# Moving the last quarter of an outer product from VectorE to ScalarE in the bilinear update of a graph network

## The chip, the cores and the metric

The kernel runs on one core of one Trainium2 chip. The metric is the device time of one launch in microseconds; lower is better. A core has five engines that run their own instruction queues and meet only at semaphores: TensorE (PE; its weight loads are listed apart as PEld), VectorE (DVE), ScalarE (ACT), GpSimd (POOL) and SyncE (SP).

## What is computed

Four graph-network layers update 3125 nodes with 160 features each (64 scalars, and 32 vectors of 3 components). The change concerns the node update of the second layer (layer index 1), where the aggregated messages `a0`, `a1` meet the node's own features `xs`, `xv`:

```python
u0 = jnp.einsum('nu,nv,uvw->nw', xs, a0, Wu_ss) * INV64 + jnp.einsum('nui,nvi,uvw->nw', xv, a1, Wu_vv) * (INV_SQRT3 * INV32)
u1 = jnp.einsum('nu,nvi,uvw->nwi', xs, a1, Wu_sv) * INV_SQRT2048 + jnp.einsum('nui,nv,uvw->nwi', xv, a0, Wu_vs) * INV_SQRT2048
u0 = u0 + xs @ Lu_s * INV8
```

The first term of `u0` needs, for each node, all 64 x 64 products `xs[u] * a0[v]`, and then a matrix product of these 4096 numbers with `Wu_ss`.

## The kernel before

The nodes are padded to 25 blocks of 128, one node to a partition. `x_all[:, b, :]` holds the features of block b and `conv_all[:, b, :]` the aggregated messages. After the second layer's messages are summed, all engines pass a barrier and run a loop over the 25 blocks, the bilinear stage. It has no other work beside it: it stands between two barriers. In each block:

- ScalarE (lines 784 to 797) copies 128 columns of both operands into `xs` (L787, L788), and, when TensorE has transposed these (L1015), copies the transposes to `xsT` (L791). Then come ten copies of 128x512 from PSUM to `zT` (L796), numbered q = 0 to 9, into two buffers in turn.
- TensorE (lines 994 to 1035) makes the matmuls for `u1` from `xsT` (L1022, eight of 512 columns in two passes each), and then works through ten chunks of 512 products: transpose chunk q + 1 (four transposes, L1009), wait for ScalarE's copy of chunk q, multiply it with its weights into one PSUM bank (L1033). Chunks 0 to 7 come from `zs`, two from each quarter `zs[:, p, :]`; chunks 8 and 9 come from `zv`. PE waits on `z_s` before the chunks 0, 2, 4 and 6 and on `z_v` before chunk 8.
- VectorE (`bilinear`, lines 1219 to 1262) makes the four quarters of `zs` (L1231, one instruction of 128x1024 products each, for 16 values of u and all 64 of v), then for the three components the products of `u1` from PSUM and their sum (L1238 twice, L1248), and last the sums that update `x_all` (L1253, L1258, L1260). L1258 waits for TensorE's last matmul of the block (`z_mm`). The next block's first L1231 waits for L1260 (`done`).
- GpSimd (lines 599 to 615) makes `zv`: three products of 128x1024 (L607) and two sums (L614), for the next block as soon as the last transposes of this block are done.

All of an engine's work is in the order in which it is written; what sets the order between engines is the semaphores in `bsem`. Several of them start with a credit (lines 356, 357), so that the first block's waits pass. `zT_ps` counts the transposed chunks, ten to a block, with a credit of ten.

Of the kernel before, what the change touches and what calls it, by code (L numbers as in the profile page):

```python
# [10 lines left out]
ACT = mybir.ActivationFunctionType  # L11
AX = mybir.AxisListType
ds = bass.ds
# [18 lines left out]
S, V, D = 64, 32, 160  # L32
# [9 lines left out]
NG = GSS + GVV  # L42
# [45 lines left out]
def gnn_kernel(nc, A, out):  # L88
    ctx = ExitStack()
    with ctx:  # L90
# [3 lines left out]
        def sem(name):  # L94
            return ctx.enter_context(nc.semaphore(name))
# [22 lines left out]
        x_all = sb("x_all", [P, NB, D])  # L118
# [185 lines left out]
        for l in range(4):  # L304
# [6 lines left out]
            for n, k in (("got", BT),) + ((("nodes_in", 2), ("rows_in", 2)) if l == 1 else  # L311
# [6 lines left out]
        nsem["summed"], nsem["paired"] = sem("n_summed"), sem("n_paired")  # L318
        psem = {n: sem("p_" + n) for n in ("xs", "xT_ps", "xT", "out_ps", "row", "row2", "back")}
        psem["stored"] = [sem(f"p_stored{k}") for k in range(U)]  # L320
        bsem = {n: sem("b_" + n) for n in ("ax", "axT_ps", "axT", "y_ps", "y_used", "z_s", "z_v", "zT_ps", "zT",
                                           "z_mm", "done")}
        ssem = {n: sem("s_" + n) for n in ("src_in", "src_ps", "src_out", "zero", "filled", "range_ps", "range_in", "dstf", "base_in", "base_ps",
                                           "span_in", "span_ps", "carry_in", "carry_ps")}
# [297 lines left out]
        def _(act):  # L622
# [75 lines left out]
            for l in range(LAYERS):  # L698
# [83 lines left out]
                if l == 1:  # L782
                    z = bsem
                    with act.Fori(0, NB) as b:
                        act.wait_ge(z["axT_ps"], b + 1)
                        act.sem_inc(go, 1)
                        nc.scalar.activation(xs[:, 0:1, 0:P], conv_all[:, ds(b, 1), 0:P], ACT.Copy)  # L787
                        nc.scalar.activation(xs[:, 1:2, 0:P], x_all[:, ds(b, 1), 0:P], ACT.Copy).then_inc(z["ax"], 1)  # L788
                        act.wait_ge(z["axT_ps"], b + 2)
                        act.wait_ge(z["y_ps"], b + 1)  # L790
                        nc.scalar.activation(xsT[0:S, 0, :], banks[0][0:S, 0:2 * P], ACT.Copy).then_inc(z["axT"], 1)  # L791
                        for q in range(NG):
                            n = b * NG + q
                            act.wait_ge(z["zT_ps"], n + 1 + NG)
                            act.wait_ge(z["z_mm"], n + 1)
                            nc.scalar.activation(zT[:, q % 2, :], banks[1 + q % 2][:, :], ACT.Copy)\  # L796
                                .then_inc(z["zT"], 1)
                    barrier(act, "act")
                act.wait_ge(r["func_in"], l + 1 + (l >= 2))
                nc.scalar.activation(small[:, 12, :], small[:, 11, :], ACT.Sqrt).then_inc(r["func_out"], 1)  # L800
# [6 lines left out]
        def _(pe):  # L807
# [63 lines left out]
            for l in range(LAYERS):  # L871
# [121 lines left out]
                if l == 1:  # L993
                    z = bsem

                    def transposed(b, q):

                        if q < GSS:
                            src = zs[:, q // 2, :]
                            if q % 2 == 0:  # L1000
                                pe.wait_ge(z["z_s"], b * 4 + q // 2 + 1)
                        else:
                            src = zv[:, 0, :]
                            if q % 2 == 0:
                                pe.wait_ge(z["z_v"], b * 5 + 5)
                        pe.wait_ge(z["zT"], b * NG + q + 1)
                        for c in range(4):
                            c0 = 512 * (q % 2) + P * c
                            last = tr(banks[1 + q % 2][:, P * c:P * c + P], src[:, c0:c0 + P], ident[:, :])  # L1009
                        last.then_inc(z["zT_ps"], 1)  # L1010

                    with pe.Fori(0, NB) as b:
                        pe.wait_ge(z["ax"], b + 1)
                        for h in range(2):
                            last = tr(banks[0][:, P * h:P * h + P], xs[:, h, 0:P], ident[:, :])  # L1015
                        last.then_inc(z["axT_ps"], 1)
                        pe.wait_ge(z["axT"], b + 1)
                        pe.wait_ge(z["y_used"], b + 1)
                        for c in range(4):
                            h, wt = (1, wu_sv) if c < 2 else (0, wu_vs)  # L1020
                            cols = wt[:, :].rearrange("u (r w) -> u w r", w=V)[:, 16 * (c % 2):16 * (c % 2) + 16, :]
                            last = mm(banks[4 + c][:, :], xsT[0:S, 0, P * h:P * h + P], cols, start=True, stop=True)  # L1022
                        last.then_inc(z["y_ps"], 1)
                        transposed(b, 0)
                        for q in range(NG):
                            if q + 1 < NG:
                                transposed(b, q + 1)
                            pe.wait_ge(z["zT"], b * NG + q + 1 + 2)
                            if q == 0:
                                pe.wait_ge(z["done"], b + 1)  # L1030
                            for c in range(4):
                                wt = wu_ss[:, 4 * q + c, :] if q < GSS else wu_vv[:, 4 * (q % 2) + c, :]
                                last = mm(banks[3][:, 0:S], zT[:, q % 2, P * c:P * c + P], wt,  # L1033
                                          start=(q == 0 and c == 0), stop=(q == NG - 1 and c == 3))
                            last.then_inc(z["z_mm"], 1)
                    barrier(pe, "pe")
# [6 lines left out]
        def _(dve):  # L1043
# [175 lines left out]
            def bilinear():  # L1219
# [4 lines left out]
                with dve.Fori(0, NB) as b:  # L1224
                    def cols(t, c0, n):
                        return t[:, ds(b, 1), c0:c0 + n].rearrange("p o c -> p (o c)")

                    for p in range(4):

                        dve.wait_ge(z["zT_ps"], b * NG + 2 * p + 2)  # L1230
                        v.tensor_tensor(zs[:, p, :].rearrange("p (u v) -> p u v", v=S),  # L1231
# [284 lines left out]
```

## Time and profile before

| what | us |
|---|---|
| median of three runs | 6068.0 |
| lowest and highest of them | 6064.13, 6073.07 |
| the profiled execution, its own time | 6076.16 |
| its span, first to last instruction | 6074.4 |
| of this the bilinear stage | 678.0 |
| VectorE busy in the stage | 629.5 |
| TensorE busy in the stage | 649.1 |
| ScalarE busy in the stage | 168.8 |
| GpSimd busy in the stage | 285.3 |

The profiled execution is a single one, so sums of its rows are made against its own time. Matmuls are pipelined and their ends are modelled: a TensorE that is listed as busy need not be at its peak. The granted clock is TensorE's, as a share of 2.4 GHz: 0.50 is 1.2 GHz, 1.00 is 2.4 GHz, and a number between is a mean over a stretch that had both. Where a row ends in square brackets, it tells how long the engine was idle before the instruction and which instruction ended that; "issue" there means that the profile shows nothing that it waited for.

### The profile page before, as it was taken

Reading aid. Unit: us, or ns where it says so; the run is one execution under the profiler, and the core shown is the slowest. Engines: PE = TensorE matmul, PEld = TensorE weight load, DVE = VectorE, ACT = ScalarE, POOL = GpSimd, SP = SyncE. Lnnn points to the kernel's source line nnn. Section 1 sums busy time; section 2 is a strip of 40 time slices with the busy share of each in tenths; the row PEclk is TensorE's granted clock in tenths of the full one; section 3 lists DMA queues with packets and bytes.
Section 4 is the critical chain, followed back from the end, with each engine's and each line's share of the span. In section 5 each row is a group of like instructions: output and inputs, shape, how many; then the busy total and the mean of one; then the engine's idle time right before and its main releaser. Section 6 shows DMA issues by size and latency. Waiting matters only on the chain. (4 is left out here: it accounts for less than half of the span.)

```text
span 6074.4 us, 106768 instructions
## 1 busy us (share of the span) xinstructions
PE 4632.9 (76%) x21924; PEld 2783.7 (46%) x21925; DVE 3001.8 (49%) x7144; ACT 1650.5 (27%) x5170; POOL 3920.9 (65%) x3399
## 2 busy tenths in 40 slices
PE   3888888776666666666399997777878678888885
PEld 2444434435445554544277774333333344444443
DVE  4444444334444444444499995444444344444443
ACT  1333333321111111111022222333333223333331
POOL 0777777507888888888444432777777337777771
PEclk9888888886666666666577666888888879999997
DMA  4222222325656655655300001222222212222222
GB/s 123 77 78 77 78 76 78 81 84 91 87 86 87 88 86 87 87 85 86 72 0 0 0 0 34 75 76 74 76 75 74 72 49 76 75 76 76 74 76 71
DMA packets 438835, 428.64 MB, mean 71 GB/s; under 512 B 128216, under 2 KB 368008, under 8 KB 438680
## 3 DMA queue, kind: packets, MB, share of 16 engines
q0 software_dynamic: 233856, 266.94, 23.9%
q1 hardware_dynamic: 174310, 132.91, 7.9%
q10 hardware_dynamic: 30642, 28.52, 1.5%
q14 instruction: 21, 0.17, 0.0%
q8 instruction: 6, 0.10, 0.0%
HBM read 317.16 MB, written 110.87 MB: 70 GB/s over the span
## 5 line engine op out<-in xcount | busy, mean ns | idle before, releaser
L578 POOL DMA_INDIRECT gathered<-table,idx_slot x2448 | 2324.7, 950 | 1150.4 <-issue 1116.6
L560 POOL DMA_INDIRECT copy<-gathered,idx_slot x808 | 1308.0, 1619 | 451.2 <-ACT gathered L728 233.8
L747 ACT ACTIVATE ebuf<-ps,mask_k 128x96 f32<-128x96 f32 (+1 forms) x3030 | 750.0, 339 | 1114.7 <-PE ps L897 1104.5
L904 PE MATMUL ps<-ebuf 128*128 128x448 f32 (+1 forms) x1512 | 860.4, 655 | 111.8 <-ACT ebuf L747 72.0
L1345 DVE TENSOR_TENSOR ebuf<-ps,gathered 128x256 f32<-128x256 f32 x606 | 257.2, 425 | 1291.3 <-POOLq L576 1096.2
L886 PE MATMUL ps<-w,hidT 64*128 64x192 f32 (+1 forms) x4872 | 772.5, 380 | 4.4 <-ACT hidT L703 4.4
L886 PEld LDWEIGHTS ps<-w,hidT 64*128 64x128 f32 (+1 forms) x4872 | 579.0, 209 | 371.6 <-issue 331.0
L897 PE MATMUL ps<-ebuf 128*32 128x320 f32 x4848 | 468.7, 460 | 236.6 <-DVE ebuf L1355 236.1
L1350 DVE TENSOR_TENSOR ebuf<-ps,gathered 128x384 f32<-128x384 f32 x1212 | 612.5, 546 | 0.0
L926 PE MATMUL ps<-ebuf 128*120 128x128 f32 x1616 | 342.8, 379 | 335.7 <-DVE ebuf L1291 335.6
L878 PE MATMUL ps<-attr,w 128*128 128x256 f32 (+1 forms) x1224 | 548.5, 533 | 38.8 <-DMA attr<-in_a8T 14.5
L933 PE MATMUL ps<-ebuf 120*128 120x160 f32 x1616 | 456.6, 456 | 158.2 <-ACT ebuf L722 158.2
L926 PEld LDWEIGHTS ps<-ebuf 128*120 128x120 f32 x1616 | 289.4, 264 | 466.4 <-DVE ebuf L1291 466.0
L703 ACT ACTIVATE hidT<-ps 128x256 f32<-128x256 f32 (+1 forms) x612 | 278.2, 455 | 744.2 <-PE ps L878 738.4
L933 PEld LDWEIGHTS ps<-ebuf 120*128 120x128 f32 x1616 | 383.0, 301 | 211.3 <-issue 211.3
L904 PEld LDWEIGHTS ps<-ebuf 128*128 128x128 f32 x1512 | 293.0, 219 | 403.0 <-issue 385.4
L607 POOL TENSOR_TENSOR aggT<-x_all,conv_all 128x1024 f32 x75 | 146.5, 1980 | 425.3 <-PE ps L1009 363.5
L1307 DVE TENSOR_TENSOR idx_slot<-dups,srcf 128x4 f32 x202 | 36.1, 179 | 773.0 <-POOLq L558 771.9
L728 ACT ACTIVATE gathered<-ps 128x640 f32 x202 | 142.0, 703 | 737.8 <-PE ps L937 517.6
L897 PEld LDWEIGHTS ps<-ebuf 128*32 128x32 f32 x4848 | 96.5, 109 | 534.5 <-DVE ebuf L1355 419.9
L878 PEld LDWEIGHTS ps<-attr,w 128*128 128x128 f32 (+1 forms) x1224 | 212.0, 204 | 153.4 <-issue 110.4
L796 ACT ACTIVATE ebuf<-ps 128x512 f32<-128x512 f32 x250 | 149.3, 597 | 477.6 <-PE ps L1009 477.6
(267 smaller groups left out, 5581.9 us busy)
## 6 DMA issues: line engine op xcount, KB each, us to landing
ebuf<-src_rows SPq DMA_DIRECT2D x202, 256.0 KB, 3.6
gathered<-table,idx_slot POOLq DMA_INDIRECT x2448
ebuf<-table SPq DMA_DIRECT2D x202, 75.0 KB, 2.1
copy<-gathered,idx_slot POOLq DMA_INDIRECT x808, 3.4
agg<-agg_stage ACTq DMA_DIRECT2D x50, 224.0 KB
agg_in<-agg SPq DMA_DIRECT2D x50, 224.0 KB, 2.7
table<-ebuf SPq DMA_DIRECT2D x25, 400.0 KB, 2.3
copy<-aggT ACTq DMA_DIRECT2D x8, 1040.0 KB
```

Of the source, the lines that this page charges most:

```text
L560: pool.indirect_dma_start(copies[j][:, :], bass.IndirectOffsetOnAxis(ap=idx_slot[:, s0:s0 + 1], axis=0), gathered[:, h, j, :], None, compu ...
L578: pool.indirect_dma_start(gathered[:, h, j, 0:D], None, table[l][:, :], bass.IndirectOffsetOnAxis(ap=idx_slot[:, h * BT + j:h * BT + j + 1 ...
L703: nc.scalar.activation(hidT[0:hrows[l], 0:hcols[l]], ps_hid[0:hrows[l], 0:hcols[l]], FC[l]["act"])\
L747: last = nc.scalar.activation(stage[:, a, c1:c1 + V * m].rearrange("p (m c) -> p m c", c=V), win_chunks[:, c0:c0 + step * (m - 1) + 1:step ...
L878: mm(ps_hid[0:hrows[l], 0:hcols[l]], w1[l][:, :], attr2[:, a, 0:hcols[l]], start=True, stop=True)\
L886: last = mm(ps_w[:, a, j, 0:2 * WW], hidT[r0:r0 + f, P * j % hcols[l]:P * j % hcols[l] + P], w2[l][r0:r0 + f, :], start=True, stop=True)
L897: last = mm(ps_win[32 * j:32 * j + 32, 0:MCH * V], hotk[:, a, j, :, :].rearrange("p k r -> p (k r)"), msg[:, a, j, :], start=True, stop=True)
L904: mm(ps_node[:, 0:wagg], s2[:, a, :], stage[:, a, 0:wagg], start=False, stop=False)\
L926: last = mm(banks[5 + a][0:GN * KW, P * j:P * j + P], coef[:, a, j, :, :].rearrange("p r k -> p (r k)"), same[:, a, j, :], start=True, sto ...
L933: last = mm(ps_w[:, a, j, 0:D], coefT[0:GN * KW, a, P * j:P * j + P], nodes[0:GN * KW, a, :], start=False, stop=False)
L1345: v.tensor_tensor(m[:, :, 2:5:2, :], w[:, :, 0:S].rearrange("p j (h c) -> p j h c", h=2), e[:, :, 0:S].rearrange("p j (h c) -> p j h c", h ...
L1350: last = v.tensor_tensor(m[:, :, c1:c1 + 2 * step + 1:step, :], w[:, :, c0:c0 + V].unsqueeze(2).broadcast_to([P, BT, 3, V]), e1, ALU.mult)
```

## The change

VectorE makes three quarters of `zs` instead of four. The last quarter, `zs[:, 3, :]`, is made by ScalarE: for each of the 16 values of u one copy of the 64 columns of `conv_all`, scaled by column 48 + u of `x_all`, which is one number per partition. Four of these stand behind each of ScalarE's first four copies of L796 (q = 0 to 3). Ahead of the first of them ScalarE waits until TensorE has transposed the previous block's chunk 7, the last reader of that quarter. A new semaphore `z_a` is raised by the sixteenth copy, and TensorE waits for it before chunk 6; `z_s` now counts three to a block.

```diff
                             nc.scalar.activation(zT[:, q % 2, :], banks[1 + q % 2][:, :], ACT.Copy)\
                                 .then_inc(z["zT"], 1)
+                            if q == 0:
+
+                                act.wait_ge(z["zT_ps"], b * NG + 8)
+                                act.sem_inc(go, 1)
+                            if q < 4:
+                                for u in range(4 * q, 4 * q + 4):
+                                    last = nc.scalar.activation(
+                                        zs[:, 3, S * u:S * u + S].unsqueeze(1), conv_all[:, ds(b, 1), 0:S], ACT.Copy,
+                                        scale=x_all[:, ds(b, 1), 48 + u:49 + u].rearrange("p o c -> p (o c)"))
+                                if q == 3:
+                                    last.then_inc(z["z_a"], 1)
...
                             src = zs[:, q // 2, :]
-                            if q % 2 == 0:
-                                pe.wait_ge(z["z_s"], b * 4 + q // 2 + 1)
+                            if q == 6:
+                                pe.wait_ge(z["z_a"], b + 1)
+                            elif q % 2 == 0:
+                                pe.wait_ge(z["z_s"], b * 3 + q // 2 + 1)
...
-                    for p in range(4):
+                    for p in range(3):
 
                         dve.wait_ge(z["zT_ps"], b * NG + 2 * p + 2)
```

## Rows read from the trace of the kernel before

**Rows 1.** The page's head and its part 1, whole span.

```profile
span 6074.4 us, 106768 instructions
PE 4632.9 (76%) x21924; PEld 2783.7 (46%) x21925; DVE 3001.8 (49%) x7144; ACT 1650.5 (27%) x5170; POOL 3920.9 (65%) x3399
```

**Rows 2.** Stretches: length, busy PE, PEld, DVE, ACT, POOL, clock; blocks, last the stage.

```profile
2996.40:3023.50 27.10, 25.98 (x97) 20.46 (x98) 23.93 (x14) 5.66 (x11) 14.07 (x5) 0.50 0.00 1
...
3244.24:3270.22 25.98, 25.35 (x132) 19.64 (x131) 24.70 (x17) 6.75 (x13) 11.20 (x6) 0.70 0.00 0
3270.22:3296.58 26.36, 25.73 (x129) 21.14 (x128) 25.08 (x17) 6.74 (x13) 9.50 (x5) 0.67 0.00 0
3296.58:3325.32 28.74, 28.27 (x136) 19.12 (x134) 27.46 (x17) 6.75 (x13) 15.92 (x8) 0.76 0.00 0
3325.32:3350.05 24.73, 21.65 (x129) 17.65 (x129) 23.45 (x16) 6.75 (x13) 8.06 (x5) 0.78 0.00 0
3350.05:3379.82 29.77, 29.14 (x127) 25.95 (x126) 23.49 (x16) 6.74 (x13) 9.43 (x5) 0.50 0.00 0
3379.82:3408.05 28.23, 27.76 (x136) 19.53 (x135) 26.96 (x16) 6.75 (x13) 13.65 (x7) 0.74 0.00 0
2996.40:3674.40 678.00, 649.05 (x3250) 503.29 (x3250) 629.51 (x400) 168.78 (x325) 285.25 (x125) 0.70 0.00 0
```

**Rows 3.** Groups by line and form, 2900 to 3700: count, busy, mean ns, idle before.

```profile
L1231 DVE TENSOR_TENSOR ebuf<-x_all,conv_all 128x1024 f32 x100 | 211.7, 2174 | 15.9 <-DVE x_all L1260 15.5 <-SPq L246 0.5
L1009 PE MATMUL ps<-ident,ebuf 128*128 128x128 f32 x800 | 177.1, 372 | 14.8 <-DVE ebuf L1231 14.8
```

**Rows 4.** Waits, 3000 to 3600: total us, times, longest.

```profile
DVE x_all L1258 <- PE ps L1033: 17.2, 3, 7.0
```

**Rows 5.** Timeline of TensorE at two block starts: start, us, instruction.

```profile
3297.54 3.61 PE L1022 MATMUL ps<-wu_vs,xsT 64*128 64x512 f32 x4
3301.08 1.97 PE L1009 MATMUL ps<-ident,ebuf 128*128 128x128 f32 x8
...
3328.17 1.96 PE L1009 MATMUL ps<-ident,ebuf 128*128 128x128 f32 x8 [2.61 <-DVE ebuf L1231]
```

**Rows 6.** Timeline of GpSimd and VectorE, products of one block.

```profile
3272.05 3.11 POOL L614 TENSOR_TENSOR aggT<-aggT 128x1024 f32<-128x1024 f32 x1 [0.18 <-POOL aggT L614]
3272.87 3.37 DVE L1231 TENSOR_TENSOR ebuf<-x_all,conv_all 128x1024 f32 x1
...
3277.30 1.21 DVE L1231 TENSOR_TENSOR ebuf<-x_all,conv_all 128x1024 f32 x1
3278.43 1.21 DVE L1238 TENSOR_TENSOR agg_in<-ps,conv_all 128x1024 f32<-128x1024 f32 x1
```

**Rows 7.** Timeline, end of the last block.

```profile
3670.58 2.03 PE L1033 MATMUL ps<-wu_vv,ebuf 128*128 128x64 f32 x16
...
3673.46 0.32 DVE L1253 SCALAR_TENSOR_TENSOR upd<-x_all,self_all 128x160 f32 x1
3673.90 0.26 DVE L1258 TENSOR_TENSOR x_all<-upd 128x96 f32 x1
```

**Rows 8.** Timeline of ScalarE: copies in two blocks, and five scaled copies elsewhere.

```profile
3282.80 0.60 ACT L796 ACTIVATE ebuf<-ps 128x512 f32<-128x512 f32 x1 [1.86 <-PE ps L1009]
...
3308.30 0.60 ACT L796 ACTIVATE ebuf<-ps 128x512 f32<-128x512 f32 x1 [1.81 <-PE ps L1009]
3309.58 0.60 ACT L796 ACTIVATE ebuf<-ps 128x512 f32<-128x512 f32 x1 [0.68 <-PE ps L1009]
...
4000.08 1.24 ACT L747 ACTIVATE ebuf<-ps,mask_k 128x64 f32<-128x64 f32 x5 [1.65 <-PE ps L897]
```

**Rows 9.** Groups of ScalarE by line and form, whole span.

```profile
L747 ACT ACTIVATE ebuf<-ps,mask_k 128x64 f32<-128x64 f32 x606 | 189.9, 313 | 1114.7 <-PE ps L897 1104.5 <-issue 10.1
L787 ACT ACTIVATE xs<-conv_all 128x128 f32 x25 | 7.6, 302 | 87.7 <-SPq L246 87.7
```

**Rows 10.** The instructions of L747: shortest, median, longest in ns.

```profile
L747 ACT ACTIVATE ebuf<-ps,mask_k x3030: 313/342/362, 157.9 to 5957.7; 128x96 f32<-128x96 f32 x152, 128x64 f32<-128x64 f32 x38
```

More of the change, by code:

```diff
@@ L320, in gnn_kernel @@
         psem["stored"] = [sem(f"p_stored{k}") for k in range(U)]
-        bsem = {n: sem("b_" + n) for n in ("ax", "axT_ps", "axT", "y_ps", "y_used", "z_s", "z_v", "zT_ps", "zT",
+        bsem = {n: sem("b_" + n) for n in ("ax", "axT_ps", "axT", "y_ps", "y_used", "z_s", "z_a", "z_v", "zT_ps", "zT",
                                            "z_mm", "done")}
```

## The prediction

> **What bounds the kernel now.** I read the page first. Its busy shares (TensorE 76%, GpSimd 65%, VectorE 49%) are averages over stages with different limits and settle nothing [rows 1]; the diff touches one stage, so that stage has to be cut out. It is the loop over 25 blocks in `bilinear`, from 2996.40 to 3674.40 us. The view by stretches gives it 678.0 us, 11% of the span, with TensorE busy for 649.1, VectorE for 629.5, GpSimd for 285.3 and ScalarE for 168.8 [rows 2]. Two engines are above 92%, so the question is which of them ends a block. The blocks settle into a group of four lengths, 25.98, 26.36, 28.74 and 24.73 us (mean 26.45), and the granted clock in them is 0.67 to 0.78: TensorE is at 1.2 GHz for part of every block and at 2.4 GHz for the rest [rows 2].
>
> The groups by line then show who waits. TensorE's transposes (L1009) waited for VectorE's products (L1231) for 14.8 us in all [rows 3]. VectorE's last sums (L1258) waited for TensorE for 17.2 us in three blocks only [rows 4]. So VectorE ends 22 of 25 blocks, but with little room: some 13 of the 14.8 us are five waits like the 2.61 ahead of the transposes at 3328.17, one in each group of four blocks, while the first transposes of the block before, at 3301.08, follow the matmuls that started at 3297.54 with no wait [rows 5]. Two engines are almost equally late, and the change relieves one of them.
>
> **VectorE's part: what is removed.** Per block one of four L1231 goes. The group's mean is 2174 ns [rows 3], but this is not the price. An L1231 that falls beside GpSimd's work is held up: the one at 3272.87 took 3.37 us while GpSimd's L614 ran from 3272.05 for 3.11 [rows 6]. The one removed is the last of the four, and by then GpSimd has finished: it takes 1.21 us in 23 of the 25 blocks, like that at 3277.30, and the next instruction starts 1.13 us after it (3278.43) [rows 6]. GpSimd's own five products and sums stay, and the three L1231 left stay beside them. The removal is therefore worth 1.13 x 25 = 28.3 us of VectorE's path, not 2.17 x 25 = 54.
>
> **TensorE's part: how much of that is passed on.** TensorE's work per block is unchanged. If its clock stays as it is, the stage can only lose the time in which TensorE waited for L1231, 14.8 us [rows 3], and what VectorE does after TensorE's last matmul. In the last block that matmul group started at 3670.58 and took 2.03, so it ended at 3672.61; L1253 started at 3673.46 and L1258 at 3673.90 [rows 7]. VectorE 1.13 earlier would bring L1258 to 3672.77, just behind the matmuls: 1.1 us. Together 14.8 + 1.1 = 15.9 us. This is less than 28.3, so TensorE becomes the bound and 12.4 us of VectorE's relief turn into a longer wait of L1258 for TensorE.
>
> **ScalarE's part: what is added.** Sixteen copies of 128x64 with a per-partition scale, four behind each of a block's first four copies of L796. The nearest row is L747 with 128x64 and a scale from a tile, 313 ns each; five such copies in a row (four of them 96 wide) took 1.24 us, 0.25 each, since they overlap [rows 8, 9]. That reads PSUM; the new ones read SBUF, where L787 takes 302 ns for 128 columns with a fixed scale [rows 9]. Four of them cost 4 x 0.25 = 0.99 us if they overlap, and 4 x 0.36 = 1.45 if nothing does (0.362 is the longest L747 [rows 10]). I take 0.99, as the rows are consecutive copies of the same kind. Where do they lie? With TensorE at 1.2 GHz ScalarE idles for 1.86 us between two copies (3282.80): hidden. At 2.4 GHz it idles for 0.68 (3309.58): 0.99 - 0.68 = 0.31 us is not hidden, and the next L796, queued behind them, makes TensorE wait [rows 8]. Of the four gaps only the one behind the fourth copy is at 2.4 GHz already, in 13 of the 25 blocks by the starts of L796 (3308.30 to 3309.58 is one such step of 1.28 us); the first gap is covered by matmuls of the preceding step. 13 x 0.31 = 4.0 us; with 1.45 it is 13 x 0.77 = 10.0.
>
> The other edits are costed at nothing. ScalarE's wait on `zT_ps` behind the first copy asks for a transpose of the previous block, and the copy ahead of it has already waited for a later one; were it not so, the scaled copies and the L796 queued behind them would stand, and TensorE with them. TensorE's new wait for `z_a` before its seventh group of transposes comes about 3.2 us after the start of the fourth L796 (three steps of 1.28 less 0.6 for the transposes), while the scaled copies end 0.6 + 0.99 = 1.6 us after it; without that cover TensorE itself would stand. The address steps of ScalarE's queue run ahead of the engine.
>
> The Trainium skill, "ScalarE: Activation LUTs", section "Rules for kernel authors", speaks against this move: it sends a plain multiply to VectorE and not to ScalarE. Counted by engine time alone the rule is right here, as an estimate 16 x 0.25 = 4.0 us on ScalarE for 1.13 us on VectorE, which on the path would be 2.8 x 25 = 71 us; the idle rows of L796 say that most of it is covered.
>
> **The clock.** Nothing in the rows lets TensorE's step lengths be taken as fixed. A step from copy to copy is 1.86 + 0.60 = 2.45 us at 1.2 GHz and 1.28 at 2.4 GHz [rows 8]. In each settled block the clock spends a part at the lower level, and two such blocks never left it: that from 3350.05 has 0.50 throughout and lasts 29.77 us, the next one 28.23 [rows 2]. Such a pair costs 29.77 + 28.23 - 2 x 26.45 = 5.1 us over two ordinary blocks. When block lengths change, the places at which the clock rises change too. From below nothing excludes a gain. I charge one more such pair, since there were two in 22 settled blocks and the group of four that now repeats is broken up: 5.1 us.
>
> **The sum.** -15.9 + 4.0 + 5.1 = -6.8 us. The profiled execution took 6076.2 us (span 6074.4), so 6069.4 on its own terms; it stands 8.2 above the median of 6068.0, and with the same step the median becomes 6061.
>
> **Rivals.** (1) *VectorE stays the bound.* If TensorE's clock rises a step or two earlier than now, because it waits less before the first transposes, the whole 28.3 us comes through: 6040. For it: VectorE ends 22 of 25 blocks now. Against it: 2.61 us of room on TensorE in one block of four, 0.65 per block, is less than 1.13. (2) *The clock goes the other way: slower.* The mechanism is TensorE spending more whole blocks at 1.2 GHz, because its steps now fall differently and because a gap behind the fourth copy thins its stream. Place: the steps between copies 2 and 9. Price: 5.1 us for each pair. The gain without it is 15.9 - 4.0 = 11.9 us, so it is decided at three further pairs (15.3). With five, it is 25.5 - 11.9 = +13.6: 6082. For it: the pairs are in the rows, and the first 27 us ran at 0.50 [rows 2]. Against it: a group of four lengths repeats, so the loop does settle. (3) *ScalarE sets the pace.* If a scaled copy costs over 0.47 us, four overfill the 1.86 us and the steps behind the second, third and fourth copy grow; from 0.50 on, 3 x 0.14 x 25 = 10.5 us eat the gain of 15.9 - 5.1 = 10.8. At 0.6 us it is 3 x 0.54 x 25 = 40 us, less 10.8: 6097. For it: address and scale come from SBUF at a register's offset, which no row shows. Against it: no copy of that kind is above 0.362 [rows 10]. This is what the skill's rule named above would make of the time. (4) *It does nothing:* all of VectorE's relief becomes wait; this is the weak end of the forecast.
>
> **How the numbers follow.** About 0.2% (12 us) is what a measurement of this kernel tells from no change. Forecast, TensorE takes over and the gain is 0 to 16 us: 0.55, of which 0.14 lies beyond 12 us. Rival 1: 0.13, faster. Rival 2: 0.24, of which 0.17 is slower by over 12 us. Rival 3: 0.08, slower. So faster 0.27, slower 0.25, same 0.48. The forecast's own range is 6052 to 6068. The range for 8 in 10 must reach most of rival 2 (6082 and a little more) and the nearer half of rival 1: 6044 to 6088.
>
> **What would show it.** Right: three L1231 per block, L1258's wait for TensorE well above 17.2 us, TensorE's wait for L1231 near zero, a step of about 1.6 us behind the fourth copy in blocks that have risen by then, and a stage some 7 us shorter. Rival 1: the wait for L1231 stays and the stage's granted clock is above 0.70. Rival 2: more blocks at 0.50 and the stage's clock below 0.70. Rival 3: L796 idle falls to nothing after the first three copies, and the new copies have a mean above 0.45 us. Wrong altogether: a change of time outside the stage.

## The result and the profile after

The changed kernel is slower. Its median of five runs is 6094.06 us (6091.56 to 6096.81), against 6064.13 for the kernel before beside it (6058.84 to 6073.07): a ratio of 1.0048, with an interval of 1.0033 to 1.0063. The forecast was 6061, in a range of 6044 to 6088, so its sign is wrong and its size by some 33 us; the second rival (TensorE spends more of the stage at 1.2 GHz) is what happened.

In the changed kernel L1244 is VectorE's product (L1231 before), L1022 TensorE's transpose (L1009), L1046 the short matmul (L1033), L1035 the long one (L1022 before), L1271 the last sum (L1258), and L804 the new scaled copy. The page of after, head and part 1:

```profile
span 6092.3 us, 107518 instructions
PE 4658.2 (76%) x21924; PEld 2815.8 (46%) x21925; DVE 2962.5 (49%) x7119; ACT 1741.6 (29%) x5570; POOL 3945.5 (65%) x3399
```

The whole span tells little, as in [rows 1]. The stage is what to cut out. The view by stretches of after (length; busy PE, PEld, DVE, ACT, POOL; granted clock), first the stage, then the block from 3357.91, then four parts of that block as TensorE goes through it: the first long matmuls, the rest of them, the transposes and steps, the last 2.6 us:

```profile
2990.44:3693.21 702.77, 689.89 (x3250) 546.74 (x3250) 590.22 (x375) 260.00 (x725) 314.71 (x125) 0.65 0.00 0
3357.91:3389.39 31.48, 31.01 (x131) 25.38 (x130) 23.01 (x15) 10.43 (x29) 12.88 (x6) 0.57 0.00 0
3357.30:3358.70 1.40, 1.40 (x2) 0.50 (x3) 0.79 (x1) 0.00 (x0) 1.40 (x1) 1.00 0.00 0
3358.90:3364.30 5.40, 5.40 (x7) 1.53 (x5) 5.40 (x3) 0.00 (x0) 5.22 (x3) 0.50 0.00 0
3364.40:3386.00 21.60, 21.60 (x105) 21.29 (x105) 15.90 (x11) 9.06 (x25) 3.78 (x2) 0.50 0.00 0
3386.10:3388.70 2.60, 2.22 (x19) 1.92 (x18) 0.57 (x2) 1.34 (x4) 2.11 (x2) 1.00 0.00 0
```

The two profiled executions lie 17.9 us apart (6076.16 and 6094.06; that of before stood above its median). In them the stage went from 678.0 [rows 2] to 702.8 us, so it holds all of the loss: the rest of the program was 7 us shorter, which is less than runs of one kernel differ by. The stage's granted clock went from 0.70 to 0.65. With two levels that is a share of 2 x (1 - 0.70) = 60% at 1.2 GHz before and 70% after, some 407 and 492 us. The parts of the block show where it falls: TensorE is busy for every microsecond of the long matmuls, and in the midst of them the clock goes from 1.00 to 0.50. It came back only behind the next 21.6 us of transposes and steps, at the end of the block. A block of this kind lasts 31.48 us, and there are five (from 3077.94, 3166.56, 3357.91, 3443.14 and 3531.78); the group of 25.98, 26.36, 28.74 and 24.73 is gone.

The groups by line and form of after (count; busy, mean ns; idle before), 2900 to 3760:

```profile
L1046 PE MATMUL ps<-wu_ss,ebuf 128*128 128x64 f32 x1600 | 307.5, 360 | 0.0
L1244 DVE TENSOR_TENSOR ebuf<-x_all,conv_all 128x1024 f32 x75 | 204.4, 2777 | 15.9 <-DVE x_all L1273 15.5 <-SPq L246 0.5
L1022 PE MATMUL ps<-ident,ebuf 128*128 128x128 f32 x800 | 191.6, 396 | 0.3 <-DVE ebuf L1244 0.3
L804 ACT ACTIVATE ebuf<-conv_all,x_all 128x64 f32 x400 | 105.2, 337 | 0.0
```

and its waits, 2990 to 3720 (total us, times, longest):

```profile
DVE x_all L1271 <- PE ps L1046: 81.2, 18, 8.8
```

TensorE's wait for VectorE's products fell from 14.8 to 0.3 us [rows 3], and VectorE's wait for TensorE rose from 17.2 us in three blocks [rows 4] to 81.2 in 18. So TensorE took over, as forecast, in 18 blocks of 25. What was not forecast in size: the same 800 transposes rose from a mean of 372 ns [rows 3] to 396, because more of them ran at 1.2 GHz.

A count makes this sharper. Between the third and the tenth copy L796 of a block lie seven steps of some 2.45 or some 1.28 us, 175 in the stage. By the starts of L796 in the trace, 62 of them are long (over 2.0 us) before and 101 after: 39 x 1.17 = +45.6 us. Between the first and the last block's long matmuls the trace has +45.3 us from first to tenth copy, -3.3 from the tenth copy to the next long matmuls (two blocks of before are slow to their end), and -12.9 between the long matmuls and the first transposes, the wait that the change took away: some +29 in all; the end of the last block gives 4 back, which leaves the stage's +25. The change did bring TensorE what it waited for, and the clock took more than three times as much.

### The profile page after: what moved, and what is told of

It is laid out like the page before. It is cut to its first block and busy times, and to the rows that moved or that the text cites. A ratio compares the mean times of both kernels' runs of the same rounds, so it can differ in the third digit from the quotient of the medians.

```text
span 6092.3 us, 107518 instructions
## 1 busy us (share of the span) xinstructions
PE 4658.2 (76%) x21924; PEld 2815.8 (46%) x21925; DVE 2962.5 (49%) x7119; ACT 1741.6 (29%) x5570; POOL 3945.5 (65%) x3399
## 5 line engine op out<-in xcount | busy, mean ns | idle before, releaser
L747 ACT ACTIVATE ebuf<-ps,mask_k 128x96 f32<-128x96 f32 (+1 forms) x3030 | 749.9, 339 | 1113.4 <-PE ps L908 1095.3
L607 POOL TENSOR_TENSOR aggT<-x_all,conv_all 128x1024 f32 x75 | 161.8, 2183 | 427.5 <-PE ps L1022 365.7
L1046 PEld LDWEIGHTS ps<-wu_ss,ebuf 128*128 128x128 f32 x1600 | 304.5, 283 | 7.8 <-ACT ebuf L796 7.8
L1046 PE MATMUL ps<-wu_ss,ebuf 128*128 128x64 f32 x1600 | 307.5, 360 | 0.0
```

The lines of the kernel that those rows point to most:

```text
L747: last = nc.scalar.activation(stage[:, a, c1:c1 + V * m].rearrange("p (m c) -> p m c", c=V), win_chunks[:, c0:c0 + step * (m - 1) + 1:step ...
```

## Experiments

The theory under test (A, the clock): once VectorE no longer ends the blocks, TensorE runs on without waits, its clock stays at 1.2 GHz for more of each block, and this costs more than the waits did. Its rivals: the copies on ScalarE or their place cost the time; VectorE's length sets the blocks in some way that goes with the relief; VectorE's products lie worse beside GpSimd's.

"Long steps" below is this count, out of 175 (the table gives none where added matmuls change the steps). Stage and clock are those of one profiled execution of each kernel, the stage of before from its first product L1231, 0.3 us less than in [rows 2]; medians and ratios are against runs of the kernel before beside them.

| kernel | median us | ratio [interval] | stage us | clock in it | long steps |
|---|---|---|---|---|---|
| before | 6064 | 1 | 677.7 | 0.70 | 62 |
| after | 6094 | 1.0048 [1.0033, 1.0063] | 702.8 | 0.65 | 101 |
| 1 VectorE's relief alone | 6104 | 1.0053 [1.0035, 1.0071] | 704.7 | 0.65 | 102 |
| 2 ScalarE's copies alone | 6075 | 1.0003 [0.9990, 1.0015] | 664.3 | 0.72 | 52 |
| 3 after, copies earlier | 6097 | 1.0041 [1.0025, 1.0057] | 705.0 | 0.65 | 103 |
| 4 half the relief | 6089 | 1.0038 [1.0023, 1.0053] | 703.0 | 0.66 | 94 |
| 5 twice the relief | 6111 | 1.0075 [1.0061, 1.0088] | 710.2 | 0.64 | 106 |
| 6 after, added matmuls | 6109 | 1.0079 [1.0062, 1.0096] | 715.9 | 0.73 | - |
| 7 before, added matmuls | 6106 | 1.0071 [1.0054, 1.0088] | 710.6 | 0.74 | - |
| 8 after, 128 rows | 6039 | 0.9952 [0.9938, 0.9966] | 645.2 | 0.86 | 48 |
| 9 before, 128 rows | 6039 | 0.9960 [0.9942, 0.9977] | 644.1 | 0.87 | 30 |
| 10 experiment 3, 128 rows | 6042 | 0.9962 [0.9947, 0.9976] | 651.9 | 0.85 | 50 |
| 11 experiment 9, GpSimd early | 5932 | 0.9782 [0.9767, 0.9796] | 538.5 | 0.99 | 0 |
| 12 experiment 10, GpSimd early | 5933 | 0.9785 [0.9771, 0.9799] | 538.7 | 1.00 | 0 |
| 13 before, GpSimd early | 6107 | 1.0063 [1.0041, 1.0085] | 717.3 | 0.64 | 114 |
| 14 after, GpSimd early | 6102 | 1.0055 [1.0038, 1.0073] | 707.0 | 0.65 | 105 |

### Which half of the change costs: VectorE's relief, ScalarE's copies, or their place (1 to 3)

Experiment 1 takes the copies out of the changed kernel, and TensorE's wait for them.

```diff
-                            if q < 4:
-                                for u in range(4 * q, 4 * q + 4):
...
-                            if q == 6:
-                                pe.wait_ge(z["z_a"], b + 1)
-                            elif q % 2 == 0:
+                            if q % 2 == 0 and q < 6:
                                 pe.wait_ge(z["z_s"], b * 3 + q // 2 + 1)
```

> Left out: the last quarter of the outer product is made by nobody, TensorE transposes whatever lies there. VectorE makes three products per block and ScalarE has no added copies. Theory A (the clock): the loss comes from TensorE setting the pace and spending more of the stage at 1.2 GHz, whatever ScalarE does; then this kernel is about as slow as the changed one, 6080 to 6100 us, stage 690 to 710 us, its granted clock at or below 0.68. Theory B (ScalarE's copies): the copies behind the first four L796 hold TensorE up and thin its stream; without them the stage falls to 660 to 668 us and the time to 6048 to 6056 us.

Measured: 6104.26, some 4 us above the range of the clock theory, with 102 long steps and six blocks of 31.5 us. Its stage (ScalarE busy for 168.78 us, as before):

```profile
3006.31:3711.00 704.69, 691.05 (x3250) 548.03 (x3250) 588.27 (x375) 168.78 (x325) 316.21 (x125) 0.65 0.00 0
```

Nothing was added to ScalarE, and yet the whole loss was there.

Experiment 2 is the kernel before with the sixteen copies added, into a tile that nobody reads; VectorE keeps its four products.

```diff
+                            if q < 4:
+                                for u in range(4 * q, 4 * q + 4):
+                                    nc.scalar.activation(
+                                        gathered[:, :, :, :].rearrange("p h j c -> p (h j c)")[:, S * u:S * u + S].unsqueeze(1),
+                                        conv_all[:, ds(b, 1), 0:S], ACT.Copy,
```

> The kernel before, with ScalarE's sixteen scaled copies per block added behind its first four copies, into a tile that nobody reads; VectorE still makes all four products. Theory A (the clock, through TensorE's pace): VectorE still ends the blocks, so the time stays within 6058 to 6075 us. Theory B (the copies themselves cost the time): 6085 to 6100 us.

Measured: 6074.77, no difference from the kernel before. The group of four block lengths of [rows 2] is there from end to end, here without the slow pair that the profile of before shows twice; the stage is 13 us shorter in this one execution, which the medians do not bear out.

Experiment 3 is the changed kernel with all sixteen copies behind L791, ahead of the block's first copy.

```diff
                         nc.scalar.activation(xsT[0:S, 0, :], banks[0][0:S, 0:2 * P], ACT.Copy).then_inc(z["axT"], 1)
+                        act.wait_ge(z["zT_ps"], b * NG + 8)
+                        act.sem_inc(go, 1)
+                        for u in range(16):
+                            last = nc.scalar.activation(
+                                zs[:, 3, S * u:S * u + S].unsqueeze(1), conv_all[:, ds(b, 1), 0:S], ACT.Copy,
```

> The changed kernel with its sixteen copies moved up behind ScalarE's copy L791, where TensorE makes the long matmuls of 512 columns for 7 us and ScalarE idles for 8 us. Theory A: no better than the first kernel of this set and about as slow as the changed kernel, 6080 to 6100 us. Theory B: the copies are hidden and the relief comes through, 6048 to 6056 us.

Measured: 6096.89, as slow as the change, with 103 long steps. No copy now stands between two copies L796, so the gap behind the fourth copy, by which the second rival explained itself, is not the cause. The three runs together: the loss is that of VectorE's relief.

### How much relief it takes (4 and 5)

Experiment 4 is the kernel before with its fourth product half as wide, so that VectorE is relieved of 0.5 us in place of 1.13 where that product lies alone.

```diff
+                        n = 16 if p < 3 else 8
...
-                        v.tensor_tensor(zs[:, p, :].rearrange("p (u v) -> p u v", v=S),
+                        v.tensor_tensor(zs[:, p, 0:S * n].rearrange("p (u v) -> p u v", v=S),
```

> The kernel before with VectorE's fourth product half as wide (8 of 16 rows of the outer product, the rest left out): half of the relief, 0.56 us per block, nothing on ScalarE. Rival B, linear in the relief: half of the loss of the whole relief (+40 by the first experiment, +30 by the change), so +15 to +20, 6080 to 6085. Theory A (a rhythm that either holds or breaks): nothing in between; either the group of four blocks holds and the gain is up to 0.56 x 25 = 14 us (6050 to 6068, no block at 1.2 GHz from end to end beyond those of before), or it breaks and the time is that of the whole relief (6090 to 6110).

Experiment 5 is experiment 1 with the third product gone as well, and TensorE's wait for it.

```diff
...
-                    for p in range(3):
+                    for p in range(2):
```

> Like the first experiment (VectorE relieved of the fourth product, made by nobody), but VectorE is relieved of the third product as well; the transposes read what is left in the tile, so half of the scalar outer product is left out. Theory A (VectorE's relief alone lets TensorE's steps fall so that its clock stays low longer; VectorE is off the path by then): a second relief does nothing more, 6090 to 6112, stage 695 to 715, some VectorE waits for TensorE 1.1 us longer, and blocks of about 31.5 us at 1.2 GHz from end to end as before. Rival B (VectorE's length itself sets the block, in whatever way): a second 1.13 x 25 = 28 us moves the time again, to about 6065 if it is a gain, 6125 to 6135 if relief costs what it cost the first time.

Measured: 6088.56 and 6110.75. Twice the relief gave what the clock theory expected and not the 6125 to 6135 of its rival. Half the relief missed every range: the clock theory had expected nothing between 6068 and 6090, and the rival's 6080 to 6085 is nearer. Its trace shows why: the rhythm neither held nor broke, but blocks of 31.5 us stand among blocks of the old group. VectorE's wait for TensorE in experiment 4, then the stretch of experiment 5's stage, one block of it, and its last wait:

```profile
DVE x_all L1259 <- PE ps L1033: 39.9, 11, 7.6
...
2992.64:3702.79 710.15, 697.58 (x3250) 554.75 (x3250) 494.61 (x350) 168.75 (x325) 302.96 (x125) 0.64 0.00 0
3222.37:3253.86 31.49, 31.02 (x131) 25.44 (x130) 19.79 (x14) 6.75 (x13) 12.12 (x6) 0.57 0.00 0
...
DVE x_all L1258 <- PE ps L1033: 141.2, 25, 10.2
```

In experiment 5 VectorE waits for TensorE in all 25 blocks, so TensorE sets every one of them and never waits for VectorE's products; and this is the slowest of the three. In order of products taken away (0, half, one, two) the long steps are 62, 94, 102 and 106, and the blocks that VectorE ends, 25 less the count of that wait, are 22, 14, 7 and 0. The loss (0.38, 0.53 and 0.75%) does not grow as the relief does. The second product was worth more than the first, as it lay beside GpSimd's work (3.27 us in the mean in experiment 1): VectorE's busy time in the stage is 629.5 us before, 588.3 with one product gone and 494.6 with two. In these three runs the loss grows rather with the blocks that VectorE no longer ends (8, 15 and 22). How much the first half product does by itself is not settled: the counts are of one execution each, that of experiment 4 took 6098.85, and its seven times reach from 6076.70 to 6107.85.

### TensorE's clock by added work (6 and 7)

Both add ten matmuls of 128x512 on zeros to each block, one behind each chunk's matmuls, as useless work for TensorE: once to the kernel after, once to the kernel before.

```diff
                             last.then_inc(z["z_mm"], 1)
+                            mm(banks[0][:, 0:512], zeros_bf[:, 0:P], zeros_bf[:, 0:512], start=True, stop=True)
```

> The changed kernel with ten useless matmuls per block (bf16, zeros, 128x512, into a bank that nobody reads), one behind each chunk's matmuls: TensorE gets 250 more instructions and nothing is saved. Theory A: the denser stream lifts the clock soon after the first chunk of each block; the added 0.2 us per chunk at 2.4 GHz is less than the 1.17 us that a chunk saves there, so the kernel gets faster than the changed one by 30 to 70 us: 6025 to 6065 us, granted clock of the stage above 0.8. If the clock is not what binds, the added work makes it slower by 25 x 10 x 0.2 to 0.4 = 50 to 100 us: 6145 to 6195 us.

> The kernel before with the same ten useless matmuls per block. Theory A: TensorE is off the path at the higher clock and VectorE ends every block, so it is faster than before by up to 30 us (6035 to 6062 us) but slower than e7 by VectorE's 10 to 28 us. If the clock is not what binds: 6110 to 6165 us.

Measured: 6108.69 and 6105.55, outside what either theory expected. Three blocks of experiment 6, which then repeat to the end, and the added matmuls themselves:

```profile
3191.67:3218.12 26.45, 25.66 (x138) 19.13 (x140) 22.98 (x15) 10.37 (x29) 12.88 (x6) 0.81 0.00 0
3218.12:3245.00 26.88, 26.09 (x138) 19.45 (x140) 22.98 (x16) 10.43 (x29) 12.88 (x6) 0.81 0.00 0
3245.00:3277.01 32.01, 31.05 (x138) 24.51 (x140) 22.98 (x16) 10.43 (x29) 12.88 (x6) 0.63 0.00 0
...
L1049 PE MATMUL ps<-zeros_bf 128*128 128x512 bf16 x175 | 79.6, 455 | 0.0
```

The stage's clock did rise, from 0.65 to 0.73, and by the starts of L796 61 steps are long in place of 101 (56 in experiment 7). But a step grew from 1.28 to 1.49 us at 2.4 GHz and from 2.45 to 2.88 at 1.2, which for ten is 2.1 to 4.3 us in a block that TensorE ends. (The profile lists 175 of the 250 added matmuls, at 0.455 us each.) The two effects cannot be told apart by the time, so these runs decide nothing. They do show that before and after became alike (6106 and 6109).

### TensorE's clock without added work: the idle rows of the long matmuls (8 to 10)

The long matmuls use 64 of TensorE's 128 rows ("64*128" in [rows 5]), and it is in them that the clock falls. These kernels give them 128 rows: the weights are loaded twice, and the left operand sits in a tile whose lower 64 rows are zero. Count and width of the matmuls stay.

```diff
-        wu_sv = sb("wu_sv", [S, V * V])
+        wu_sv = sb("wu_sv", [P, V * V])
...
-                            last = mm(banks[4 + c][:, :], xsT[0:S, 0, P * h:P * h + P], cols, start=True, stop=True)
+                            last = mm(banks[4 + c][:, :], xsB[:, P * h:P * h + P], cols, start=True, stop=True)
```

The changed kernel, the kernel before, and experiment 3 with it:

> The changed kernel with the long matmuls of the stage (512 columns, 64 rows) made over 128 rows: the lower 64 rows of the stationary operand are zeros and those of the moving one a second copy of the weights, so the result and the number of matmuls and columns are unchanged. It asks whether the clock falls there because half of the array's rows stand idle. Theory A: if so the clock stays at 2.4 GHz through the block, the stage's granted clock goes above 0.9, TensorE is no longer the bound, VectorE's blocks of 24 to 25 us remain, the stage takes 600 to 630 us and the time is 6000 to 6025 us. Theory B: the number of matmuls is the same and the copies are still there, so 6085 to 6100 us.

> The kernel before with the long matmuls of the stage over 128 rows, as in e4; VectorE makes four products. Theory A (the clock decides, and VectorE's relief is worth its 28 us only where TensorE is not the bound): this kernel gains less than e4, by up to 28 us: blocks as long as VectorE's own path, 25 to 26.5 us, stage 625 to 655 us, time 6035 to 6060 us. If e4's gain had come from the 128 rows alone, with no part of VectorE's relief in it, this kernel is as fast as e4, within 8 us.

> The changed kernel with its copies moved up behind L791 and the long matmuls over 128 rows. If the copies between the first L796 cost nothing even where TensorE runs at 2.4 GHz (steps of 1.43 us with them against 1.28 in e4's rows, but VectorE ends the block), this is as fast as e4, within 6 us; if they do cost there, up to 4 x 0.15 x 25 = 15 us faster than e4.

Measured: 6039.3, 6038.93 and 6042.37. The first falls short of what the clock theory expected of it (6000 to 6025, a clock above 0.9); the other two are as fast as the first, as they would be if the rows alone brought the gain. The stage of the changed kernel with 128 rows; then, of the kernel before with 128 rows, the stage, one of its longest blocks (they last 22.0 to 30.3 us from the second on), and the groups of its products (L1234) and transposes (L1011):

```profile
2987.80:3632.99 645.19, 597.68 (x3250) 444.47 (x3250) 583.83 (x375) 256.48 (x725) 289.58 (x125) 0.86 0.00 0
...
2990.36:3634.44 644.08, 570.09 (x3250) 424.81 (x3250) 601.71 (x400) 166.51 (x325) 279.59 (x125) 0.87 0.00 0
3173.34:3203.59 30.25, 26.69 (x138) 16.49 (x136) 28.98 (x16) 6.64 (x13) 20.46 (x9) 0.94 0.00 0
...
L1234 DVE TENSOR_TENSOR ebuf<-x_all,conv_all 128x1024 f32 x100 | 178.7, 1846 | 15.9 <-DVE x_all L1263 15.5 <-SPq L247 0.5
L1011 PE MATMUL ps<-ident,ebuf 128*128 128x128 f32 x800 | 138.4, 308 | 22.2 <-DVE ebuf L1234 22.2
```

The same instructions over twice the rows, and the clock goes from 0.65 to 0.86 in the changed kernel and from 0.70 to 0.87 in the kernel before; the changed kernel gains 55 us, the kernel before 22 (6061 beside it). The loss of the change is gone with it. But the relief is still worth nothing: 645.2 and 651.9 us of stage with it, 644.1 without, and the long steps go from 30 to 48 and 50. Here TensorE still waits 22.2 us for VectorE's products, and its long matmuls 34.2 us more for VectorE to have read their banks (by the waits of the trace); VectorE's products still take 1846 ns in the mean instead of 1.21 us alone [rows 6], because they lie beside GpSimd's. That is a second suspect, and the next runs take it away.

### VectorE beside GpSimd (11 to 14)

GpSimd's three products of a block need nothing from TensorE. In these kernels they start behind VectorE's first product from PSUM of the block before (the new semaphore `z_g`), so that they lie beside VectorE's sums and not beside its products; the result goes to a tile of its own, and only GpSimd's last add still waits for the transposes.

```diff
-                        pool.wait_ge(z["zT_ps"], b * NG + NG)
+                        pool.wait_ge(z["z_g"], b + 1)
...
+                            if i == 1:
+                                pool.wait_ge(z["zT_ps"], b * NG + NG)
+                                held()
+                            pool.tensor_tensor(zr if i else zv[:, 0, :], zv[:, 0, :], zv[:, 1 + i, :], ALU.add)\
```

With 128 rows, in the kernel before and in experiment 10:

> The kernel before with long matmuls over 128 rows (6039) and, besides, GpSimd's products of a block started when VectorE begins its own sums of the block before, into a tile of their own; only GpSimd's last add still waits for the transposes. Theory C (at the higher clock the blocks end late on VectorE because its products lie beside GpSimd's and are held up to 3.38 us instead of 1.21): the products fall to 1.21 us, all but at most one per block, VectorE's block becomes 20 to 22.5 us, TensorE ends the blocks, stage 590 to 630, time 5980 to 6020. Rival D (GpSimd's neighbourhood is not what holds the blocks; TensorE's clock takes back whatever VectorE gives): products at 1.21 but stage 640 or more, time 6030 to 6060.

> The same with the changed kernel (copies on ScalarE, placed ahead of the block's first copy, long matmuls over 128 rows: 6042) in place of the kernel before. Theory C: if TensorE ends the blocks of the run above, the relief of VectorE changes nothing: within 10 us of that run, 5980 to 6025. If VectorE still ended them there, the relief shows at last: up to 1.13 x 25 = 28 us less than that run. Rival D: 6030 to 6060 like that run; a time more than 12 us above that run would show once more that relief by itself costs.

Measured: 5931.99 and 5932.74, below every expectation and 2.2% faster than the kernel before. Of experiment 11 the stage, one block, the group of its products (L1240), its wait for the long matmuls, and of the timeline of that block four long matmuls and GpSimd beside VectorE:

```profile
2981.67:3520.13 538.46, 516.28 (x3250) 371.56 (x3250) 488.83 (x400) 166.11 (x325) 263.23 (x125) 0.99 0.00 0
3199.43:3220.85 21.42, 20.62 (x131) 14.82 (x130) 19.27 (x16) 6.64 (x13) 10.38 (x5) 1.00 0.00 0
...
L1240 DVE TENSOR_TENSOR ebuf<-x_all,conv_all 128x1024 f32 x100 | 120.9, 1272 | 15.9 <-DVE x_all L1271 15.4 <-SPq L247 0.5
...
DVE agg_in L1247 <- PE ps L1030: 18.3, 21, 0.9
...
3201.16 3.62 PE L1030 MATMUL ps<-wu_vs,xsB 128*128 128x512 f32 x4
...
3206.52 5.66 POOL L609 TENSOR_TENSOR aggT<-x_all,conv_all 128x1024 f32 x3 [8.89 <-DVE agg_in L1247]
...
3209.75 1.22 DVE L1247 TENSOR_TENSOR agg_in<-ps,conv_all 128x1024 f32<-128x1024 f32 x1
```

From the second block on all last 20.5 to 21.4 us at 2.4 GHz, and no step is long. VectorE's products went to 1272 ns in the mean, and its products from PSUM (L1247) take 1.22 us beside GpSimd's as they do alone. Of experiment 12, with the relief:

```profile
2987.99:3526.68 538.69, 516.38 (x3250) 371.31 (x3250) 458.88 (x375) 261.74 (x725) 262.50 (x125) 1.00 0.00 0
...
DVE agg_in L1256 <- PE ps L1039: 48.5, 24, 2.1
```

The same stage to 0.3 us. VectorE's wait for the long matmuls is 48.5 us instead of 18.3: the difference of 30.2 is the price of the removed product, 28.3 by the prediction. At a steady clock the relief is turned into wait, all of it.

Both causes were changed at once there. The last two runs start GpSimd early and leave the long matmuls at 64 rows.

> The kernel before with GpSimd's products started early, as in the last two runs, but with the long matmuls as they were, over 64 rows. VectorE is relieved of more than by the change (its products fall from 2.17 to some 1.2 us). Theory A (with 64 rows a TensorE that nobody holds up stays at 1.2 GHz for more of the stage, and the more VectorE is relieved the less it matters): like the run that was relieved of two products, stage 695 to 715, about 490 us of it at 1.2 GHz, 6090 to 6115. The edit that brought 107 us at 128 rows then costs some 30 at 64. Rival C (the time was lost to VectorE's products lying beside GpSimd's, and the rows only help): most of those 107 us come here as well, 5960 to 6000.

> The changed kernel (long matmuls over 64 rows, copies where the change put them) with GpSimd's products started early. Theory A: VectorE is off the path in both, so it is within 10 us of the run above, 6085 to 6115. Rival C: 5940 to 6000, up to 28 us below the run above where VectorE still ends blocks.

Measured: 6106.73 and 6101.97, in the range of the clock theory and over 100 us above the other's. Of experiment 13 the stage, one block, the group of its products (L1237) and its last wait:

```profile
2982.33:3699.64 717.31, 704.73 (x3250) 561.73 (x3250) 498.53 (x400) 168.75 (x325) 262.68 (x125) 0.64 0.00 0
3297.36:3328.84 31.48, 31.01 (x131) 25.41 (x130) 19.76 (x17) 6.75 (x13) 10.35 (x5) 0.57 0.00 0
...
L1237 DVE TENSOR_TENSOR ebuf<-x_all,conv_all 128x1024 f32 x100 | 120.9, 1272 | 15.9 <-DVE x_all L1268 15.5 <-SPq L246 0.5
...
DVE x_all L1266 <- PE ps L1039: 148.2, 25, 8.8
```

VectorE is relieved here by 2174 - 1272 = 902 ns in each of four products, without a single instruction taken away, and the kernel is 38 us slower than before; the block of 31.48 us is the one of after, to the hundredth. With 128 rows the very same edit is worth 107 us (6039 to 5932). So it is neither ScalarE nor GpSimd: whatever makes VectorE early lets TensorE run on from block to block, and with long matmuls over 64 rows that TensorE is at 1.2 GHz for some 70% of the stage.

## Why the prediction was wrong

- **What bounds the kernel.** Right: VectorE ended 22 blocks and TensorE was almost as late.
- **VectorE's part.** The price was right: 1.13 us of a product that takes 1.21, not the group's mean, and the 28.3 us of relief were measured as 30.2 in experiment 12. That "the three L1231 left stay beside" GpSimd's work as they were did not hold. Without the cheap fourth (1.37 us in the mean) the first three took 2.44 us before, and they took 2.78 after: the third came to lie beside GpSimd (1.97 us before, 3.18 after, by the trace), while the last sums left its side (L1258 1.70 us before, L1271 0.84 after). In all VectorE's busy time in the stage fell by 39.3 us, from 629.5 to 590.2.
- **TensorE's part.** Right in kind and size: of the 14.8 us that TensorE waited for the products 14.5 went (12.9 by the steps of the trace; the ends of matmuls are modelled), and the rest of VectorE's relief became wait. That wait rose by 64.0 us, to 81.2, as TensorE's blocks grew longer besides.
- **ScalarE's part.** The price was right, the loss was not. The scaled copies take 337 ns and four of them 1.05 us and the copy behind them starts 0.95 after their start. Where the clock had risen by the fourth copy (in 12 blocks of before by the starts of L796, not 13), the step behind it was indeed longer than 1.28 us, but the next one was shorter. Copies of the block from 3226.01 of after:

```profile
3239.65 0.60 ACT L796 ACTIVATE ebuf<-ps 128x512 f32<-128x512 f32 x1 [0.83 <-PE ps L1022]
3240.15 1.05 ACT L804 ACTIVATE ebuf<-conv_all,x_all 128x64 f32 x4
3241.10 0.58 ACT L796 ACTIVATE ebuf<-ps 128x512 f32<-128x512 f32 x1
3242.22 0.60 ACT L796 ACTIVATE ebuf<-ps 128x512 f32<-128x512 f32 x1 [0.54 <-PE ps L1022]
```

  1.45 us (forecast: about 1.6) and 1.12 make 2.57, two ordinary steps are 2.56: with two buffers behind it TensorE makes the delay good at once. The 4.0 us are 0, and experiment 2 agrees. The Trainium skill's rule that a plain multiply belongs on VectorE ("ScalarE: Activation LUTs", "Rules for kernel authors") would have given the time of the third rival; no run here shows a loss from it. That this rival's 6097 lies 3 us from the measured time is chance: its copies of 0.6 us took 0.337.
- **The clock.** This is the step that failed. "I charge one more such pair ... 5.1 us" was taken from how often the slow pair occurs, and the measured term is 39 long steps, 45.6 us, nine times as much. -14.5 + 0 + 45.6 is +31.1 by the same three terms; with what the ends of blocks give back, the trace's stage has +25, and the medians differ by 30. The forecast charged a pair as if it were an accident that happens to a settled loop. It is the other way round: the settled loop was held up by VectorE, and the slow blocks are what TensorE does when it is left alone (experiments 5 and 13: it ends all 25 blocks, at a clock of 0.64). A pointer to it stood in the rows: the block of 24.73 us, the shortest of its group, at the highest clock of it, 0.78, is the one in which TensorE waited 2.61 us ahead of its transposes [rows 2, 5]. That is one place and no proof, but a forecast that removes this wait had to ask what the clock does without it, and to bound the stage by blocks like the one from 3350.05, not by one pair more.
- **The second rival** named the right thing, more of the stage at 1.2 GHz, and one of its two signs came, the clock of 0.65. The other, more blocks at 0.50 throughout, did not: the slow blocks of after have 0.57. Its price of five pairs, +13.6, was half of what came, and its reason, a thinned stream behind the fourth copy, fell with experiments 1 and 3.

Open: why an unhindered TensorE gets its clock back as late as it does. The traces show that in after it falls 0.7 to 3.8 us into the long matmuls of all blocks from the second on, and rises 6.9 to 21.9 us behind the first transposes (before: 6.9 to 14.5, and twice not at all in the block). What sets the moment of the rise was not isolated, and no run gave the changed kernel the waits back to see whether its clock recovers.

## What to carry to other kernels

Before work is taken from an engine that ends the blocks, look at what TensorE's granted clock does in the blocks where TensorE waits and where it does not: if it falls in the middle of unbroken work, the engine that becomes the bound may be slower alone than it was when held up, and a relief can cost time. Mend the clock first (here the matmuls over 64 rows), then the contention (GpSimd beside VectorE's products), and only then is it worth asking what a relief brings: here 0.4%, then 1.8%, then nothing. Experiment 11, at 0.978 of the kernel before, beats both kernels and needs no work on ScalarE.

## What was not expected of the hardware

- TensorE at 1.2 GHz while it is busy without a gap: 5.40 us busy out of 5.40, clock 0.50, in matmuls over 64 rows. With zero rows added to make 128, the clock over the stage is 0.87 in place of 0.70.
- The long matmuls themselves hardly take longer at the lower clock: four take 3.61 us at 0.50 [rows 5] and 3.62 over 128 rows in experiment 11, where the clock is 1.00; in the kernel before the starts of two lie 0.87 us apart in the mean at 0.50 and 0.89 at 1.00. The price of the fall is paid by the transposes and short matmuls behind them.
- VectorE's products beside GpSimd's take up to 3.38 us instead of 1.22. The Trainium skill ("SBUF — State Buffer", "Terms") says that the two engines share a pair of ports, and that one that holds it blocks the other for a whole instruction. The rows agree: 2174 ns in the mean before, 1272 with GpSimd moved. VectorE's products from PSUM are not held up: 1.22 us beside GpSimd in experiment 11.
